# Differential attention: the causal mask of the second row block is added by VectorE in the pass that takes the maximum

## The chip, the cores and the metric

The kernel runs on one core of a Trainium2 chip. The metric is the device time of one execution in microseconds (us). TensorE multiplies matrices into PSUM, VectorE and ScalarE read PSUM and SBUF, GpSimd works on SBUF, and SyncE issues most of the transfers; each engine works through its own queue in order, and semaphores tie the queues together.

## What is computed

A decoder layer in three parts: differential attention, cross attention, and a mixture of experts. Only the first part is touched. Cut to what matters (B = 16 batches, S = 256 rows, H = 512, 32 heads of 16 in 8 groups of keys):

```
x = x + attn(layernorm(x))          # then cross attention, then the experts
q1, q2 = split(h @ wq.T);  k1, k2 = split(h @ wk.T);  v = h @ wv.T
q1, k1, q2, k2 = rope(...)          # each of 4 query heads shares a key head
causal = where(tril, 0.0, -1e30)
s1 = q1 @ k1.T * scale + causal;    a1 = softmax(s1)
s2 = q2 @ k2.T * scale + causal;    a2 = softmax(s2)
attn = (a1 - lam * a2) @ v * (1 - LAMBDA_INIT) @ wo.T
```

The two branches s1 and s2 are called br = 0 and 1 in the kernel. The softmax is computed with the maximum of each row of the masked scores taken off.

## The kernel before

The program is one block per part, one behind the other; the first is `differential_attention`. It works on half-heads h = 0 to 31: batch h // 2, and of its 32 heads one half, so 16 heads (4 groups of 4). The 256 rows of queries are two row blocks t of 128. Each half-head is worked on in six slots q, and `phases` runs over all half-heads and slots; every engine's queue is written out by its own `step(j, q)` in that order. There is no scheduler: what stands in `step` is the order.

The scores are computed twice. The first time is by query, only to find the maxima (`query_scores`, `query_masks`, `maxima`); the second time, one half-head later, is by key, with the negated maxima as two more rows of the contraction, and goes through the exponential (`key_scores`, `key_masks` L817, `exponentials` L552) into the weighted sum of the values (`weigh_values` L877). The change concerns the first time.

The scores by query of a half-head come in 12 items (`SCORES`), two per slot. An item fills two banks of PSUM, one per branch. Of each group of four heads, the first item (k % 3 == 0) is the first row block of all four heads: four pieces of 128 queries by 128 keys in a bank. The other two items are the second row block of two heads each: two pieces of 128 queries by 256 keys. So per half-head 4 items are of the first kind and 8 of the second, 256 of the second in all. Every piece is a matmul of L847. After the item's eight or four matmuls, TensorE adds the causal mask by four small matmuls of L858 (`query_masks`: the transposed mask `mask_t` against the identity `idb`, in halves of 64 rows), the last of which per bank raises `m_full`. VectorE then takes the maxima of a bank with one TENSOR_REDUCE over 512 elements (L673), which writes 4 maxima per row for an item of the first kind and 2 for the second into `mx`, and gives the bank back (`m_free`).

The banks come from a ring of three (`m_ps`, `MSLOTS`) that the items share with the projections of queries, keys and values (`project`, L779) and the output projection. `PLACE` lists which bank each use has. So an item waits for banks that were used one and a half items before.

The negated maxima of a half-head are made by `negate` (L683 and L685), which stands in VectorE's queue behind the last item of the half-head; TensorE then transposes them (`turn_max`, the row d_t<-d_nm of L762), ScalarE copies them out (L544) and SyncE places them for the scores by key.

Between the maxima VectorE's queue has, in the order of its `step`: `split` (L637, the low part of the transposed rows behind ScalarE's L510, on which the next projection waits), `negate`, the first item, `divide` (L695 to L702), `statistics` (L620, L624) and `normalise` (L630), `rope_products` (L646, L659 to L661, behind a projection), `residual` (L710), and the second item. TensorE's `step` has, in each half of a slot, the transposes or projections that are due, two scores by key with their masks, and an item; at its end the weighted sum and the transposes of L762.

Of the kernel before, what the change touches and what calls it, by code (L numbers as in the profile page):

```python
# [28 lines left out]
F32 = mybir.dt.float32  # L29
# [4 lines left out]
AX_X = mybir.AxisListType.X  # L34

P = 128
B, S, D = 16, 256, 512
# [3 lines left out]
REP = HEADS // GROUPS  # L41
HALF_H, HALF_G = HEADS // 2, GROUPS // 2
# [44 lines left out]
def flat(ap):  # L87

    return ap.rearrange("p a b -> p (a b)")
# [52 lines left out]
def differential_attention(nc, x, w_qkv, w_o, lambdas, rope, ident, causal, x1):  # L142
# [7 lines left out]
    ROWS = 3 * HD  # L150
    ITEMS = [("k", 0), ("k", 1), (0, 0), (0, 1), (1, 0), (1, 1)]
    PART = 2 * HD
    with ExitStack() as ctx:
        def sb(n, s, d):
            return ctx.enter_context(nc.sbuf_tensor("d_" + n, s, d))

        def ps(n):
            return ctx.enter_context(nc.psum_tensor("d_" + n, [P, 512], F32))

        def sem(n):  # L160
            return ctx.enter_context(nc.semaphore("d_" + n))
# [6 lines left out]
        idb = sb("idb", [P, P], BF16)  # L168
        mask = sb("mask", [P, 2, P], BF16)
        mask_t = sb("mask_t", [P, 2, P], BF16)  # L170
        rope_sb = sb("rope_sb", [P, NT, 2, HD], F32)
        lam_in = sb("lam_in", [P, 4, HD], F32)
        lam_pr = sb("lam_pr", [P, 2, HD], F32)
# [17 lines left out]
        q_st = sb("q_st", [P, SLOTS, HALF_H, S], F32R)  # L191
        k_st = sb("k_st", [P, 2, GROUPS, S], F32R)
        v_sb = sb("v_sb", [P, SLOTS, NT, GROUPS, 32], F32)
        mx = sb("mx", [P, 2, 2, HALF_H, NT], F32)
# [9 lines left out]
        m_ps = [ps(f"m{i}") for i in range(MSLOTS)]  # L204
# [3 lines left out]
        consts = sem("consts")  # L208
# [8 lines left out]
        m_full = [sem(f"m_full{i}") for i in range(MSLOTS)]  # L217
        m_free = [sem(f"m_free{i}") for i in range(MSLOTS)]
# [118 lines left out]
        def _(sp):  # L337
            for hi, _, of, lo, end, to in raw:
                n = hi.shape[2]
                sp.dma_start(to, of[:, lo * n:end * n]).then_inc(consts, 16)  # L340
            sp.dma_start(idf[:], ident).then_inc(consts, 16)
            sp.dma_start(rope_sb[:].rearrange("p t a d -> p (t a d)"), rope).then_inc(consts, 16)
            sp.dma_start(flat(lam_in[:]), lambdas).then_inc(consts, 16)
            sp.dma_start(raw_mask[0], causal).then_inc(consts, 16)
            for lo in (0, 64):
                sp.dma_start(raw_mask[1][lo:lo + 64, :], causal[64 - lo:P - lo, :]).then_inc(consts, 16)
                sp.dma_start(raw_mask[2][:, lo:lo + 64], causal[:, 64 - lo:P - lo]).then_inc(consts, 16)
# [21 lines left out]
            def stack_keys(n):  # L369
# [3 lines left out]
                for br in range(2):  # L373
                    for hb in range(2):
                        src = 64 * hb + PART * br
                        sp.dma_start(k_st[64 * br:64 * br + HD, n % 2, hb:GROUPS:2, :].bitcast(F32),
                                     k_tr[src:src + HD, :, :].bitcast(F32)).then_inc(k_stacked[n % 2], 16)
                        sp.dma_start(k_st[64 * br + HD:64 * br + HD + PART, n % 2, hb:GROUPS:2, :].bitcast(F32),
                                     k_tr[src:src + PART, :, :].bitcast(F32)).then_inc(k_stacked[n % 2], 16)

            def stack_queries(h):
# [4 lines left out]
                for br in range(2):  # L386
                    row = 64 * br
                    for hb in range(2):
                        src = 64 * hb + PART * br
                        sp.dma_start(q_st[row:row + PART, h % SLOTS, hb:HALF_H:2, :].bitcast(F32),  # L390
                                     q_tr[src:src + PART, :, :].bitcast(F32)).then_inc(q_stacked[h % SLOTS], 16)
                        sp.dma_start(q_st[row + PART:row + PART + HD, h % SLOTS, hb:HALF_H:2, :].bitcast(F32),
# [93 lines left out]
        @block.scalar  # L486
        def _(act):
            a = nc.scalar
            act.wait_ge(consts, 208)
            for hi, _, _, lo, end, of in raw:  # L490
                a.copy(flat(hi[:, lo:end, :]), of).then_inc(w_hi_done, 1)
            act.wait_ge(lam_step, 2)
# [94 lines left out]
        def _(dve):  # L587
            v = nc.vector
            v.memset(flat(rot_c[:]), 1.0).then_inc(fills_v, 1)
            dve.wait_ge(consts, 208)  # L590

            v.tensor_tensor(lam_pr[:], lam_in[:, 0:4:2, :], lam_in[:, 1:4:2, :], ALU.mult).then_inc(lam_step, 1)
            dve.wait_ge(lam_step, 1)
# [1 line left out]
            v.tensor_copy(idb[:], idf[:]).then_inc(fills_v, 1)  # L595
            v.tensor_copy(flat(mask[:]), o_sb[:, 0, 0:2 * P]).then_inc(fills_v, 1)
            dve.wait_ge(t_full[0], 1)
            v.tensor_copy(flat(mask_t[:]), t_ps[0][:, 0:2 * P]).then_inc(fills_v, 1)
            for k, (hi, low, _, lo, end, of) in enumerate(raw):
                dve.wait_ge(w_hi_done, k + 1)  # L600
                v.tensor_tensor(flat(low[:, lo:end, :]), of, flat(hi[:, lo:end, :]).bitcast(F32), ALU.subtract).then_inc(w_lo_done, 1)
# [61 lines left out]
            def maxima(scores):  # L663

                for h, k in scores:
                    if k == 0 and h >= 2:
                        dve.wait_ge(nm_ready, h - 1)
                    g, r = divmod(k, 3)
                    t, first, count = (0, REP * g, REP) if r == 0 else (1, REP * g + 2 * (r - 1), 2)
                    for br in range(2):  # L670
                        slot, u = PLACE["score", h, k, br]
                        dve.wait_ge(m_full[slot], u + 1)
                        v.tensor_reduce(mx[:, h % 2, br, first:first + count, t], m_ps[slot][:].rearrange("p (a k) -> p a k", a=count),  # L673
                                        AX_X, ALU.max).then_inc(m_free[slot], 1)

            def negate(h):

# [66 lines left out]
        def _(pe):  # L744
            mm = nc.tensor.matmul
            for s in range(PSLOTS):
                pe.nop().then_inc(p_free[s], 1)
            pe.wait_ge(consts, 208)
            nc.tensor.transpose(t_ps[0][:, 0:P], raw_mask[0], idf[:])
            nc.tensor.transpose(t_ps[0][:, P:2 * P], raw_mask[2], idf[:]).then_inc(t_full[0], 1)  # L750
            pe.nop().then_inc(t_full[1], 1)
# [79 lines left out]
            def query_scores(h, k):  # L831

                half, par, s = h % 2, h // 2 % 2, h % SLOTS
                gi, r = divmod(k, 3)
                if k == 0:
                    pe.wait_ge(q_stacked[s], (h // SLOTS + 1) * 128)
                    if half == 0:
                        pe.wait_ge(k_stacked[par], (h // 4 + 1) * 128 + 32)
                banks_ = [PLACE["score", h, k, br] for br in range(2)]
                for slot, u in banks_:  # L840
                    pe.wait_ge(m_free[slot], u + 1)
                t, first, count = (0, REP * gi, REP) if r == 0 else (1, REP * gi + 2 * (r - 1), 2)
                n = P * (t + 1)
                for a in range(count):
                    for br in range(2):
                        lo, hi = 64 * br, 64 * br + ROWS
                        mm(m_ps[banks_[br][0]][:, a * n:a * n + n], q_st[lo:hi, s, first + a, t * P:t * P + P],  # L847
                           k_st[lo:hi, par, half * HALF_G + gi, 0:n], start=(a == 0), stop=False, skip_group_check=True)

            def query_masks(h, k):  # L850

                count = REP if k % 3 == 0 else 2
                for turn in range(2):
                    for br in range(2):
                        slot, _ = PLACE["score", h, k, br]
                        lo = 64 * br
                        at = 512 // count - P + 64 * (br ^ turn)
                        ins = mm(m_ps[slot][:].rearrange("p (a k) -> p a k", a=count)[:, :, at:at + 64], mask_t[lo:lo + 64, turn, :],  # L858
                                 idb[lo:lo + 64, lo:lo + 64].unsqueeze(1).to_broadcast([64, count, 64]),
                                 start=False, stop=(turn == 1), skip_group_check=True)  # L860
                        if turn == 1:
                            ins.then_inc(m_full[slot], 1)
# [1412 lines left out]
def decoder_layer(nc, x, context, w_qkv, w_o, lambdas, router, weights, rope, ident, causal, rank, out):  # L2275
    def scratch(name, shape):
        return nc.dram_tensor(name + "_scratch", shape, F32, kind="Internal").ap()

    x1, x2, x3 = [scratch(f"x{i}", [B * S, D]) for i in (1, 2, 3)]
    xt = [scratch(f"xt{i}", [B * P, DC * S]) for i in range(2)]  # L2280
    logits = scratch("logits", [B * P, NT * 32])
    w_exp = scratch("w_exp", [E * P, EW])
    x_sorted, y_sorted = [scratch(n, [TILES * TE, D]) for n in ("x_sorted", "y_sorted")]
    with nc.semaphore("prepared") as prepared:
        differential_attention(nc, x, w_qkv, w_o, lambdas, rope, ident, causal, x1)
        cross_attention(nc, x1, context, router, ident, x2, x3, xt, logits, weights, w_exp, x_sorted, prepared)
        mlp(nc, x2, x3, xt, logits, rank, weights, w_exp, x_sorted, y_sorted, ident, causal, prepared, out)
# [68 lines left out]
```

## Time and profile before

| | us |
|---|---|
| median of 3 timed runs | 3455.82 (3438.89 to 3457.29) |
| the profiled execution, its time | 3445.72 |
| its span in the trace | 3443.6 |
| TensorE busy (matmuls) | 3127.0 (91%) |
| VectorE busy | 2074.9 (60%) |
| ScalarE busy | 1652.5 (48%) |
| GpSimd busy | 681.5 (20%) |

The time in the profile is that of one execution; matmuls are pipelined, so the duration of one is not what it costs, and the distance between starts tells more. Differential attention runs from the start to about 1290 us of the span, and there the work repeats every batch, that is every two half-heads. One whole repetition, from 736.45 to 811.19 us, is used below.

### The profile page before, as it was taken

Reading aid. Unit: us, or ns where it says so; the run is one execution under the profiler, and the core shown is the slowest. Engines: PE = TensorE matmul, PEld = TensorE weight load, DVE = VectorE, ACT = ScalarE, POOL = GpSimd, SP = SyncE. Lnnn points to the kernel's source line nnn. Section 1 sums busy time; section 2 is a strip of 40 time slices with the busy share of each in tenths; the row PEclk is TensorE's granted clock in tenths of the full one; section 3 lists DMA queues with packets and bytes.
Section 4 is the critical chain, followed back from the end, with each engine's and each line's share of the span. In section 5 each row is a group of like instructions: output and inputs, shape, how many; then the busy total and the mean of one; then the engine's idle time right before and its main releaser. Section 6 shows DMA issues by size and latency. Waiting matters only on the chain. (4 is left out here: it accounts for less than half of the span.)

```text
span 3443.6 us, 54208 instructions
## 1 busy us (share of the span) xinstructions
PE 3127.0 (91%) x20386; PEld 2148.2 (62%) x20386; DVE 2074.9 (60%) x3376; ACT 1652.5 (48%) x2781; POOL 681.5 (20%) x767
## 2 busy tenths in 40 slices
PE   4999999999999983888888887699999999999999
PEld 3666666666666641333333332588899999988887
DVE  3776776776777643666666664444566666555544
ACT  2455555555555541455555554333466666533332
POOL 1222222222222202222222211163000000011100
PEclk8999999999999995899999999899999999999999
DMA  4334434433433404777765551687366666676642
GB/s 108 61 74 83 79 68 85 80 68 76 83 75 71 79 26 121 228 226 230 198 181 167 149 155 64 228 318 248 145 240 241 246 238 248 232 257 208 213 154 74
DMA packets 288280, 527.06 MB, mean 153 GB/s; under 512 B 70408, under 2 KB 154120, under 8 KB 282904
## 3 DMA queue, kind: packets, MB, share of 16 engines
q1 hardware_dynamic: 217672, 356.46, 38.2%
q0 software_dynamic: 18416, 128.86, 10.2%
q10 hardware_dynamic: 51936, 38.28, 3.6%
q8 instruction: 167, 2.74, 0.3%
q14 instruction: 89, 0.73, 0.1%
HBM read 294.82 MB, written 130.55 MB: 124 GB/s over the span
## 5 line engine op out<-in xcount | busy, mean ns | idle before, releaser
L552 ACT ACTIVATE d_probs<-d_e 128x512 f32<-128x512 f32 x768 | 417.3, 596 | 422.4 <-PE d_e L825 280.0
L673 DVE TENSOR_REDUCE d_mx<-d_m 128x2 f32<-128x512 f32 (+1 forms) x768 | 493.3, 684 | 163.0 <-PE d_m L858 162.0
L2026 DVE TENSOR_TENSOR f_w_lo<-f_raw,f_w_hi 128x1536 fp32r<-128x1536 f32 (+1 forms) x205 | 350.0, 1707 | 271.2 <-ACT f_w_hi L1972 271.1
L1382 DVE TENSOR_REDUCE c_mx<-c_m 128x1 f32<-128x512 f32 x512 | 329.0, 679 | 191.4 <-PE c_m L1512 191.3
L1298 ACT ACTIVATE c_probs<-c_e 128x512 f32<-128x512 f32 x512 | 289.7, 599 | 212.0 <-PE c_e L1557 196.1
L2219 PE MATMUL f_bank<-f_xh,f_w_hi 128*128 128x512 f32 (+2 forms) x1640 | 341.5, 330 | 22.6 <-DVE f_w_lo L2026 20.3
L1972 ACT CAST f_w_hi<-f_raw 128x1536 fp32r<-128x1536 f32 (+1 forms) x205 | 295.6, 1442 | 125.1 <-PE f_bank L2237 111.4
L2219 PE MATMUL f_bank<-f_xh,f_w_lo 128*128 128x512 f32 (+2 forms) x1640 | 338.7, 329 | 0.0
L2219 PE MATMUL f_bank<-f_xl,f_w_hi 128*128 128x512 f32 (+2 forms) x1640 | 338.3, 328 | 0.0
L2219 PEld LDWEIGHTS f_bank<-f_xh,f_w_hi 128*128 128x128 f32 (+1 forms) x1640 | 263.1, 184 | 56.8 <-issue 23.0
L1512 PE MATMUL c_m<-c_k_st,c_q_st 96*128 96x512 f32 x512 | 251.3, 497 | 28.7 <-DVE c_mx L1382 20.7
L2219 PEld LDWEIGHTS f_bank<-f_xh,f_w_lo 128*128 128x128 f32 (+1 forms) x1640 | 259.1, 185 | 27.7
L2219 PEld LDWEIGHTS f_bank<-f_xl,f_w_hi 128*128 128x128 f32 (+1 forms) x1640 | 259.0, 185 | 27.7
L1557 PE MATMUL c_e<-c_q_st,c_k_st 98*128 98x512 f32 x512 | 222.7, 448 | 55.6 <-ACT c_probs L1298 28.9
L2001 ACT CAST f_h_hi<-f_h 128x512 fp32r<-128x512 f32 (+2 forms) x205 | 102.3, 499 | 332.7 <-DVE f_h L2175 332.7
L2237 PE MATMUL f_bank<-f_w_hi,f_h_hi 128*128 128x512 f32 (+1 forms) x586 | 229.5, 392 | 1.5 <-DVE f_acc L2049 1.5
L2237 PE MATMUL f_bank<-f_w_lo,f_h_hi 128*128 128x512 f32 (+1 forms) x586 | 229.2, 391 | 0.0
L2237 PE MATMUL f_bank<-f_w_hi,f_h_lo 128*128 128x512 f32 (+1 forms) x586 | 228.2, 389 | 0.0
L1512 PEld LDWEIGHTS c_m<-c_k_st,c_q_st 96*128 96x128 f32 x512 | 101.8, 199 | 197.9 <-DVE c_mx L1382 134.6
L811 PE MATMUL d_e<-d_q_st,d_k_st 50*128 50x512 f32 x768 | 193.8, 499 | 32.1 <-ACT d_probs L552 30.1
L847 PE MATMUL d_m<-d_k_st,d_q_st 48*128 48x128 f32 (+1 forms) x2048 | 203.0, 296 | 11.1 <-DVE d_mx L673 7.7
L877 PE MATMUL d_o<-d_probs,d_v_sb 128*32 128x512 f32 x1536 | 210.2, 621 | 0.0
(195 smaller groups left out, 4894.2 us busy)
## 6 DMA issues: line engine op xcount, KB each, us to landing
f_raw<-weights_in SPq DMA_DIRECT2D x88, 768.0 KB, 5.3
d_q_st<-d_q_tr SPq DMA_DIRECT2D x128, 256.0 KB, 5.6
x_sorted_scratch<-c_zrow ACTq DMA_DIRECT2D x6, 3328.0 KB, 11.2
f_rows_in<-x_sorted_scratch SPq DMA_DIRECT2D x78, 256.0 KB, 3.1
y_sorted_scratch<-f_acc SPq DMA_DIRECT2D x78, 256.0 KB, 2.4
d_x_sb<-x_in SPq DMA_DIRECT2D x64, 256.0 KB, 4.6
d_q_st<-d_q_tr SPq DMA_DIRECT2D x128, 128.0 KB, 5.3
c_q_st<-c_qh SPq DMA_DIRECT2D x128, 128.0 KB, 3.4
```

What stands on the lines that cost most here:

```text
L552: a.activation(probs[:, g % PSLOTS, gi, :], e_ps[e % 2][:], ACT.Exp, scale=HD ** -0.5).then_inc(e_free[e % 2], 1)
L673: v.tensor_reduce(mx[:, h % 2, br, first:first + count, t], m_ps[slot][:].rearrange("p (a k) -> p a k", a=count), AX_X, ALU.max).then_inc( ...
L847: mm(m_ps[banks_[br][0]][:, a * n:a * n + n], q_st[lo:hi, s, first + a, t * P:t * P + P], k_st[lo:hi, par, half * HALF_G + gi, 0:n], start ...
L877: ins = mm(o_ps[to:to + 32, :], v_sb[:, h // 2 % SLOTS, kt, h % 2 * HALF_G + 2 * gp + g2, :], probs[:, g % PSLOTS, 2 * g2 + br, :], start= ...
L1298: a.activation(probs[:, ps_, j, :], e_ps[s][:], ACT.Exp, scale=XROWS ** -0.5).then_inc(e_free[s], 1)
L1382: v.tensor_reduce(mx[:, i:i + 1], m_ps[s][:], AX_X, ALU.max).then_inc(m_free[s], 1)
L1512: mm(m_ps[s][:], q_st[0:96, slot, h, c * P:c * P + P], k_st[0:96, slot, h, :], start=True, stop=True).then_inc(m_full[s], 1)
L1557: mm(e_ps[s][:], k_st[0:98, slot, 4 * t + j, c * P:c * P + P], q_st[0:98, slot, 4 * t + j, :], start=True, stop=True).then_inc(e_full[s], 1)
L1972: a.copy(w_of(w_hi, u), raw_of(u)).then_inc(w_hi_done, 1)
L2026: v.tensor_tensor(w_of(w_lo, u), raw_of(u), w_of(w_hi, u).bitcast(F32), ALU.subtract).then_inc(w_lo_done, 1)
L2219: ins = mm(dst, w[:, col:col + u.width], x[:, at % 2, c, 0:u.tokens], start=(m == 0), stop=(m == len(parts) - 1))
L2237: ins = mm(y_of(u.kind, u.n, t)[:], part[0:u.width, s, t * P:t * P + P], w[0:u.width, at:at + D], start=(u.first and m == 0), stop=(u.last ...
```

## The change

For the second row block, TensorE no longer adds the mask. The last score matmul of each branch raises `m_full`. VectorE, in place of one TENSOR_REDUCE per bank, issues for each of the bank's two pieces a `tensor_tensor_reduce`: it adds `mask_w` (128 x 256 in SBUF, zeros for the first 128 keys and the causal mask for the other 128) to the 256 scores of a row, writes the sum back to the same place in PSUM, and leaves the maximum of the sum in `mx`. The bank is given back by the second. The first row block is as before. `mask_w` is filled by one more constant load of SyncE and one small memset of VectorE, so that the count for the constants goes from 208 to 224.

```diff
+            sp.dma_start(mask_w[:, P:S], causal).then_inc(consts, 16)
...
+            v.memset(mask_w[:, 0:P], 0.0)
...
-                        v.tensor_reduce(mx[:, h % 2, br, first:first + count, t], m_ps[slot][:].rearrange("p (a k) -> p a k", a=count),
-                                        AX_X, ALU.max).then_inc(m_free[slot], 1)
+                        if t == 0:
+                            v.tensor_reduce(mx[:, h % 2, br, first:first + count, t],
+                                            m_ps[slot][:].rearrange("p (a k) -> p a k", a=count),
+                                            AX_X, ALU.max).then_inc(m_free[slot], 1)
+                            continue
+                        for a in range(count):
+                            half = m_ps[slot][:, a * S:a * S + S]
+                            ins = v.tensor_tensor_reduce(half, half, mask_w[:], 1.0, LOWEST, ALU.add, ALU.max,
+                                                         mx[:, h % 2, br, first + a, t:t + 1])
+                        ins.then_inc(m_free[slot], 1)
...
-                           k_st[lo:hi, par, half * HALF_G + gi, 0:n], start=(a == 0), stop=False, skip_group_check=True)
+                        slot = banks_[br][0]
+                        ins = mm(m_ps[slot][:, a * n:a * n + n], q_st[lo:hi, s, first + a, t * P:t * P + P],
+                                 k_st[lo:hi, par, half * HALF_G + gi, 0:n], start=(a == 0), stop=(t == 1), skip_group_check=True)
+                        if t == 1 and a == count - 1:
+                            ins.then_inc(m_full[slot], 1)
...
             def query_masks(h, k):
-                count = REP if k % 3 == 0 else 2
+                if k % 3:
+                    return
```

On VectorE, behind the products of the first key projection of a batch, there stood a bank pair of the first kind, then one of the second:

```order
L660 TENSOR_TENSOR d_rot_s<-d_m,d_rope_sb 128x16x8
L661 TENSOR_TENSOR d_rot_s<-d_m,d_rope_sb 128x16x8
L673 TENSOR_REDUCE d_mx<-d_m 128x4 x2
L673 TENSOR_REDUCE d_mx<-d_m 128x2 x2
L695 RECIPROCAL d_rec<-d_t 128x16
```

At the same place there now stands (ISA is the new operation; its second row writes the maximum):

```order
L664 TENSOR_TENSOR d_rot_s<-d_m,d_rope_sb 128x16x8
L665 TENSOR_TENSOR d_rot_s<-d_m,d_rope_sb 128x16x8
L678 TENSOR_REDUCE d_mx<-d_m 128x4 x2
L684 ISA d_m,d_mx<-d_m,d_mask_w 128x256
L684 ISA d_mx 128x1
```

The last two rows come four times, twice per bank, before the RECIPROCAL: one operation of the code is two instructions, and one reduce has become four.

On TensorE, an item of the second kind between the scores by key and the weighted sum stood so:

```order
L811 MATMUL d_e<-d_q_st,d_k_st 128x512 x2
L825 MATMUL d_e<-d_idb,d_mask 128x4x64 x4
L847 MATMUL d_m<-d_k_st,d_q_st 128x256 x4
L858 MATMUL d_m<-d_idb,d_mask_t 128x2x64 x4
L877 MATMUL d_o<-d_probs,d_v_sb 32x512 x4
```

and now so:

```order
L823 MATMUL d_e<-d_q_st,d_k_st 128x512 x2
L837 MATMUL d_e<-d_idb,d_mask 128x4x64 x4
L860 MATMUL d_m<-d_k_st,d_q_st 128x256 x4
L892 MATMUL d_o<-d_probs,d_v_sb 32x512 x4
L774 MATMUL d_t<-d_idf,d_tok 128x128 x4
```

The four mask matmuls of the item are gone, 256 times in the program; no other row of any engine has changed its place.

## Rows read from the trace of the kernel before

**Rows 1.** Windows: stretch, length, busy (instructions) of PE, PEld, DVE, ACT, POOL; PEclk, DMA, GB/s
```profile
736.45:811.19 74.74, 71.68 (x622) 46.75 (x618) 53.06 (x108) 41.08 (x78) 17.80 (x22) 1.00 0.40 77
```

**Rows 2.** Waits, 736.4 to 811.1: who <- for whom: us in total, times, longest
```profile
DVE d_mx L673 <- PE d_m L858: 9.6, 12, 2.0
...
DVE d_tr_lo L637 <- ACT d_tr_hi L510: 6.4, 4, 2.5
...
PE d_e L811 <- ACT d_probs L552: 1.3, 2, 0.9
...
PE d_t L762 <- DVE d_nm L685: 0.8, 1, 0.8
```

**Rows 3.** Groups by form, TensorE, 0 to 1300: shapes xcount | busy us, mean ns
```profile
L858 PE MATMUL d_m<-d_idb,d_mask_t 64*128 64x128 bf16 x1024 | 77.2, 226 | 0.0
```

**Rows 4.** Timeline, TensorE: start, us of the merged piece, what [idle before <-releaser]
```profile
742.95 0.48 PE L847 MATMUL d_m<-d_k_st,d_q_st 48*128 48x256 f32 x4
743.27 0.29 PE L858 MATMUL d_m<-d_idb,d_mask_t 64*128 64x128 bf16 x4
743.49 1.20 PE L779 MATMUL d_m<-d_wo_hi,d_tr_hi 128*128 128x512 f32 x4
```

**Rows 5.** Timeline, TensorE and (last row) ScalarE, behind three items of the batch
```profile
755.32 0.94 PE L779 MATMUL d_m<-d_wq_hi,d_tr_hi 128*128 128x384 f32 x4
...
782.17 0.49 PE L811 MATMUL d_e<-d_q_st,d_k_st 50*128 50x512 f32 x2 [0.95 <-ACT d_probs L552]
...
789.58 0.50 PE L811 MATMUL d_e<-d_q_st,d_k_st 50*128 50x512 f32 x2
...
788.35 1.08 ACT L552 ACTIVATE d_probs<-d_e 128x512 f32<-128x512 f32 x2 [0.94 <-PE d_e L825]
```

**Rows 6.** VectorE: timeline pieces, then groups by form of the batch (mean ns)
```profile
740.50 0.25 DVE L624 BATCH_NORM_AGGREGATE d_mv<-d_stats 128x2 f32<-128x6 f32 x2
...
743.59 1.29 DVE L673 TENSOR_REDUCE d_mx<-d_m 128x2 f32<-128x512 f32 x2 [0.74 <-PE d_m L858]
...
770.15 0.69 DVE L659 TENSOR_TENSOR d_rot_c<-d_m,d_rope_sb 128x512 f32<-128x512 f32 x1 [1.67 <-PE d_m L779]
770.76 0.41 DVE L660 TENSOR_TENSOR d_rot_s<-d_m,d_rope_sb 128x256 f32<-128x256 f32 x1
771.09 0.41 DVE L661 TENSOR_TENSOR d_rot_s<-d_m,d_rope_sb 128x256 f32<-128x256 f32 x1
...
L673 DVE TENSOR_REDUCE d_mx<-d_m 128x2 f32<-128x512 f32 x32 | 20.5, 684 | 6.4 <-PE d_m L858 6.4
...
L702 DVE TENSOR_TENSOR d_part<-d_t,d_rec 128x256 f32<-128x256 f32 x8 | 3.4, 424 | 0.3
...
L624 DVE BATCH_NORM_AGGREGATE d_mv<-d_stats 128x2 f32<-128x6 f32 x2 | 0.2, 166 | 0.1
```

**Rows 7.** Timeline, VectorE and (last row) TensorE, at two places of the batch
```profile
754.52 0.69 DVE L637 TENSOR_TENSOR d_tr_lo<-d_t,d_tr_hi 128x512 fp32r<-128x512 f32 x1 [0.74 <-ACT d_tr_hi L510]
...
763.44 0.29 DVE L646 COPY d_v_sb<-d_m 128x128 f32<-128x128 f32 x1 [0.30 <-PE d_m L779]
...
764.47 1.29 DVE L673 TENSOR_REDUCE d_mx<-d_m 128x2 f32<-128x512 f32 x2
765.86 0.20 DVE L683 TENSOR_SCALAR d_nm<-d_mx 128x64 fp32r<-128x64 f32 x1
766.08 0.23 DVE L685 SCALAR_TENSOR_TENSOR d_nm<-d_mx,d_nm 128x64 fp32r<-128x64 f32 x1
...
767.02 0.33 PE L762 MATMUL d_t<-d_idf,d_nm 128*128 128x128 f32 x1
```

**Rows 8.** Timeline, SyncE's queue: the last of the constant loads
```profile
7.18 0.63 SPq L347 DMA_DIRECT2D d_o_sb<-causal_in  x1
```

**Rows 9.** Timeline, TensorE, at the start and the end of the stage
```profile
76.26 1.12 PE L847 MATMUL d_m<-d_k_st,d_q_st 48*128 48x128 f32 x8 [0.88 <-DVE d_mx L673]
...
1222.31 0.50 PE L811 MATMUL d_e<-d_q_st,d_k_st 50*128 50x512 f32 x2 [0.95 <-ACT d_probs L552]
```

More of the change, by code:

```diff
@@ L152, in differential_attention @@
     PART = 2 * HD
+    LOWEST = -3e38
     with ExitStack() as ctx:
@@ L170, in differential_attention @@
         mask_t = sb("mask_t", [P, 2, P], BF16)
+        mask_w = sb("mask_w", [P, S], F32)
         rope_sb = sb("rope_sb", [P, NT, 2, HD], F32)
@@ L488, in _ @@
             a = nc.scalar
-            act.wait_ge(consts, 208)
+            act.wait_ge(consts, 224)
             for hi, _, _, lo, end, of in raw:
@@ L589, in _ @@
             v.memset(flat(rot_c[:]), 1.0).then_inc(fills_v, 1)
-            dve.wait_ge(consts, 208)
+            dve.wait_ge(consts, 224)
             v.tensor_tensor(lam_pr[:], lam_in[:, 0:4:2, :], lam_in[:, 1:4:2, :], ALU.mult).then_inc(lam_step, 1)
@@ L747, in _ @@
                 pe.nop().then_inc(p_free[s], 1)
-            pe.wait_ge(consts, 208)
+            pe.wait_ge(consts, 224)
             nc.tensor.transpose(t_ps[0][:, 0:P], raw_mask[0], idf[:])
@@ L846, in query_scores @@
                         lo, hi = 64 * br, 64 * br + ROWS
-                        mm(m_ps[banks_[br][0]][:, a * n:a * n + n], q_st[lo:hi, s, first + a, t * P:t * P + P],
-                           k_st[lo:hi, par, half * HALF_G + gi, 0:n], start=(a == 0), stop=False, skip_group_check=True)
+                        slot = banks_[br][0]
[3 more added lines that the diff above has]
+                            ins.then_inc(m_full[slot], 1)
             def query_masks(h, k):
-                count = REP if k % 3 == 0 else 2
+                if k % 3:
+                    return
                 for turn in range(2):
@@ L855, in query_masks @@
                         slot, _ = PLACE["score", h, k, br]
[L856 to L859, printed above, removed]
+                        lo, at = 64 * br, 64 * (br ^ turn)
+                        ins = mm(m_ps[slot][:].rearrange("p (a k) -> p a k", a=REP)[:, :, at:at + 64], mask_t[lo:lo + 64, turn, :],
+                                 idb[lo:lo + 64, lo:lo + 64].unsqueeze(1).to_broadcast([64, REP, 64]),
                                  start=False, stop=(turn == 1), skip_group_check=True)
```

## The prediction, made before the change was run

> **What bounds the kernel now.** I read the windows first, then the waits, then the timeline of one batch. The kernel has three stages; the change touches only the first, differential attention, from the start to about 1290 us. There the work repeats every two half-heads (one batch), and from 736.45 to 811.19 us stands one whole repetition: of 74.74 us TensorE is busy 71.68 and VectorE 53.06; the granted clock is 1.00, the 2.4 GHz level [rows 1]. So TensorE sets the pace and VectorE has 21.7 us of idle time per batch. The waits of that stretch say the same from the other side [rows 2]: VectorE waits 9.6 us for score banks and 6.4 us for ScalarE's casts; TensorE itself waits for VectorE once, 0.8 us, before it transposes the maxima, and twice for ScalarE's exponentials, 1.3 us. What TensorE no longer does is therefore gained, unless it then runs into one of those chains, and what VectorE does more is free until it makes TensorE wait. The later stages start behind the end of this one, so a gain or loss moves them as a whole.
>
> **What is removed from TensorE.** Each item of the second row block (two banks, four score matmuls of 256 columns) loses four mask matmuls. The form with 64x128 occurs 1024 times in the stage [rows 3]: 256 items, 16 of them per batch. Its mean of 226 ns is not its price, since the four overlap. The price is read from starts: the masks begin at 743.27 and the next work of TensorE at 743.49 [rows 4], 0.22 us per item; with the masks gone the next work can start where they did. All 256 would give 56 us.
>
> Not all of it arrives. In the batch I went through what follows each of the 16 items. Three stand ahead of a start that something else sets [rows 5, 7]: the projection at 755.32 follows VectorE's subtraction, which runs from 754.52 to 755.21; the key scores at 782.17 wait 0.95 us for ScalarE's exponentials; and those at 789.58 follow the two exponentials that start at 788.35 and take 1.08. The other thirteen flow into work that was ready: 13 x 0.22 = 2.86 us per batch, 45.8 us for 16 batches. At the end of the stage, where no projections are left, nearly every pair of key scores waits for ScalarE, as at 1222.31 [rows 9], and at its very start TensorE waits for the banks; I take 3 us off for both: **43 us**.
>
> **What VectorE gets.** For each such bank one TENSOR_REDUCE over 512 elements goes, and two passes over 256 elements come (a score half from PSUM plus the mask from SBUF, written back to PSUM, with the running maximum), each followed by a small instruction of its own that writes the maximum, 128x1. So four instructions stand for one, 512 times. The trace has no such operation; its nearest rows bound it.
> - Now: two reduces together take 1.29 us and one alone 0.684 [rows 6], so the second starts 0.60 us after the first. A bank costs 0.60.
> - Low end: L660 and L661, which read 256 elements from PSUM and a table from SBUF, start 0.33 us apart [rows 6]; I call that 0.34 with the write to PSUM. The smallest back-to-back pair, two aggregates 128x2, takes 0.25 together and 0.166 alone, so 0.08 apart [rows 6]. A bank is 2 x (0.34 + 0.08) = 0.84, that is +0.24.
> - High end: nothing overlaps. 2 x (0.424 + 0.166) = 1.18 [rows 6], that is +0.58.
>
> Below nothing is excluded: the elements stay 512 per bank at one rate and the instructions grow fourfold. I take 0.90, +0.30, nearer the low end because its rows are nearest in form (in the high end the second instruction of each pair would never overlap, which no pair of this engine here shows); the extra 0.06 stands for the write into PSUM, which no row here has. Per item that is 0.60 us, per batch 9.6: VectorE goes from 53.1 to 62.7 us in a batch that shortens to about 72. It fits, at 87%.
>
> One rule of the Trainium skill speaks against the change: "VectorE: DVE Perf Modes", section "The DRAIN you can't avoid", says that the next operation of this engine does not start until the pipeline of the one before has emptied, and its rules for authors say to keep the number of operations small. The pairs of reduces at 0.60 against 0.684 show at least the reported ends overlapping. Were the rule to hold up to those ends, the price would be the high end, 1.18, and the result the first rival below.
>
> **Where the longer VectorE makes TensorE wait.** VectorE works in order, so an item's excess E (0.60; low 0.48, high 1.16) delays all behind it until the next idle gap takes it up. Most gaps in the batch are 0.5 to 2.5 us and clear one item at once; the ring of three banks needs a bank back only about an item and a half later. Two places are tight [rows 7]. First, the subtraction at 754.52 has a gap of 0.74 ahead of it, of which TensorE's own advance takes 0.22: 0.52 is left, so E of 0.60 costs 0.08 (low 0, high 0.64). Second, the negation of the maxima: one item's excess runs into a gap of only 0.30 before 763.44, the next item comes straight behind and has 0.10 of gap, so the negated maxima, ready at 766.31, come 2E - 0.40 later, while TensorE takes them at 767.02, or 0.22 sooner after the change: slack 0.49. E of 0.60 costs 0.31 (low 0.07, high 1.43). With the banks themselves (nothing, at the high end some 0.3) I get 0.4 us per batch, low 0.1, high 2.4; times 16: **6 us**, low 2, high 38.
>
> The rest is small. The fourth constant load of the mask adds one issue to SyncE's queue, about 0.6 us each [rows 8], ahead of the last loads for which all engines wait; with the one small memset, **1 us**. The arrival of the scores itself needs no new wait: the same semaphore is raised by the last score matmul in place of the last mask.
>
> Sum: 43 - 6 - 1 = **36 us gained**; with the low price 40, with the high price 4. The profiled execution takes 3445.72 us, of which its span is 3443.6; against it that is 3409.7. The three timed runs have a median of 3455.82 and go from 3438.89 to 3457.29. I set the sum against the middle of the four, between 3445.72 and 3455.82, which is 3450.8: **3415 us**.
>
> **The rivals.**
> *The price is near the high end.* Then VectorE is busy 53.1 + 18.6 = 71.6 us of a batch of 72, every gap is used up, and the gain is eaten at the two tight places and at the banks: 3447 us. For it: two instructions of every four are tiny, and tiny ones are all fixed cost. Against it: pairs of this engine overlap [rows 6].
> *VectorE becomes the bound, and the kernel is slower.* The point from which this decides is an excess of 1.18 us per item, 53.1 + 16 x 1.18 = 72, which is a bank price of 1.19. The mechanism would be a pass that streams at half rate because it reads and writes the same bank of PSUM. 256 more elements cost 0.28 (0.69 for 512 in L659 against 0.41 for 256 in L660 [rows 6]); 0.28 more in each of the two passes of a bank makes it 0.84 + 0.56 = 1.40, an item +1.60 and VectorE's batch 78.7 us of pure work. Gaps that ScalarE sets, 6.4 us [rows 2], cannot all close: with none to a quarter of VectorE's 21.7 us of idle time left, a batch takes 79 to 84 us, +4 to +9 against now, +65 to +150 in all, about 3550. Nothing in the trace excludes it, since no row writes PSUM from VectorE.
> By the Trainium skill ("Vector Engine (DVE) Microarchitecture Reference", section "7. Points that are easy to get wrong") two-source operations with an accumulator run at half rate when both sources are fp32 in SBUF; here one lies in PSUM, so the rule as written does not apply, and no run here shows it either way.
> *The masks are mostly hidden.* TensorE's freed time falls into waits for the exponentials more often than in the batch I read. If half the items lose their 0.22, 28 - 6 - 1 leaves 21 us: 3430.
>
> That the masks would not go is excluded by the order of instructions: 256 groups of four are missing, and nothing else moved.
>
> **How the numbers follow.** Forecast 0.52, price near the high end 0.20, slower by VectorE 0.20, mostly hidden 0.08. A measurement tells some 0.5% (17 us) from no change. Faster by more than that: most of the forecast (0.48), half of the hidden case, a little of the first rival: 0.55. Slower: 0.20. Within: 0.25. The range takes in the forecast with its bounds (43 us below the fastest run of before is 3396), the hidden case and the first rival with some loss (to 3480); it leaves out the slower case.
>
> **What would show it.** In the profile after: mask matmuls of the 64x128 form gone, and next work at the end of the score matmuls; two passes with their two writes at about 0.90 us per bank from start to start; VectorE at some 62 us per batch of 72, TensorE still near 96% busy; the wait of TensorE for the negated maxima grown by some 0.3 us per batch. I am wrong if a bank costs over 1.1 us, if TensorE's waits for score banks appear in the steady part, or if its waits for the exponentials take up the 2.9 us.

## The result

The changed kernel takes 3434.75 us (median of 20 runs) against 3454.22 us of the kernel before (20 runs): a ratio of 0.9948, 95% interval 0.9937 to 0.9959. That is 19.5 us faster. The direction is the one that was predicted, and 3434.75 lies between the bounds of 3396 and 3480, but it is 20 us above the forecast of 3415: the gain is about half of the 36 us that the working promised.

One repetition of the work, the counterpart of [rows 1] (the columns are the same), and waits in it, most of which answer to [rows 2]:

```profile
653.25:726.43 73.18, 69.77 (x556) 44.82 (x554) 57.67 (x205) 41.09 (x79) 17.82 (x22) 1.00 0.39 78
```

```profile
DVE d_tr_lo L641 <- ACT d_tr_hi L513: 8.0, 5, 3.3
...
DVE d_m L684 <- PE d_m L860: 3.8, 7, 1.6
...
DVE d_mx L678 <- PE d_m L873: 2.2, 2, 1.7
...
PE d_e L823 <- ACT d_probs L555: 1.5, 2, 1.1
...
PE d_t L774 <- DVE d_nm L697: 0.8, 1, 0.8
...
PE d_m L791 <- DVE d_tr_lo L641: 0.2, 1, 0.2
```

A batch has gone from 74.74 to 73.18 us, 1.56 us less, where 2.86 less 0.4 were expected. TensorE is still busy for 95% of it and waits hardly longer than before: the maxima cost it the same 0.8 us, the exponentials 1.5 in place of 1.3. VectorE has 4.6 us more work per batch, not 9.6, and 15.5 us of idle time. So neither a wait nor VectorE has swallowed the missing 0.9 us per batch.

Where it is shows in the rows that answer to [rows 4], TensorE at the same place of the program:

```profile
732.34 0.50 PE L823 MATMUL d_e<-d_q_st,d_k_st 50*128 50x512 f32 x2
732.68 0.39 PE L837 MATMUL d_e<-d_idb,d_mask 64*128 64x256 bf16 x4
732.83 0.48 PE L860 MATMUL d_m<-d_k_st,d_q_st 48*128 48x256 f32 x4
733.24 0.96 PE L791 MATMUL d_m<-d_wo_hi,d_tr_hi 128*128 128x512 f32 x3
```

Before, the projection began 0.54 us after the first score matmul of the item (742.95 to 743.49), with the masks beginning at 0.32. Now it begins after 0.41 (732.83 to 733.24), not after 0.32. An item frees 0.13 us, not 0.22: the 0.09 us between the two stays, now behind the scores.

That holds at all items but one. When all TensorE starts of one batch of the two traces are lined up (before from 673, after from 664 us), the lead of the changed kernel grows in steps of 0.12 to 0.15 us, at 15 of 16 items, and it loses such a step again at three waits, so that 12 of 16 are left. The four others are the three places of [rows 5] and one more: a second projection behind VectorE's subtraction. The waits above show one of the two with 0.2 us.

### The profile page after: what moved, and what is told of

It reads as the page before. It is cut to its first block and busy times, and to the rows that moved or that the text cites. A ratio compares the mean times of both kernels' runs of the same rounds, so it can differ in the third digit from the quotient of the medians.

```text
span 3431.7 us, 53698 instructions
## 1 busy us (share of the span) xinstructions
PE 3106.8 (91%) x19362; PEld 2122.0 (62%) x19362; DVE 2148.9 (63%) x4913; ACT 1653.8 (48%) x2781; POOL 682.1 (20%) x767
## 5 line engine op out<-in xcount | busy, mean ns | idle before, releaser
L684 DVE CUSTOM_DVE_ANT_0 d_m<-d_m,d_mask_w 128x256 f32<-128x256 f32 x1024 | 402.8, 456 | 67.0 <-PE d_m L860 65.5
```

The source lines that it names most:

```text
L684: ins = v.tensor_tensor_reduce(half, half, mask_w[:], 1.0, LOWEST, ALU.add, ALU.max, mx[:, h % 2, br, first + a, t:t + 1])
```

## The price of a step on TensorE

The table gives the distance from the start of one piece of TensorE's work to the start of the next, as the median over about four batches of the trace of before and two of after (us; masks and scores come in pairs that start together, one per branch).

| from | to the same kind | to work on other rows or columns |
|---|---|---|
| projection, 512 columns | 0.230 | 0.326 (scores by key) |
| transpose | 0.109 | 0.203 (scores by key) |
| weighted sum, groups of four | 0.453 | 0.543 (transpose) |
| small mask, 64x128 | 0.067 | 0.150 (transpose) |
| large mask, 64x256 | 0.122 | 0.203 (transpose) |
| scores by query, 256 columns | 0.123 (its masks, on the same rows) | 0.210 (transpose, after the change) |

The last column is longer by 0.08 to 0.10 us in each row. An item before cost 0.123 + 0.067 + 0.150 = 0.340 us from its last pair of scores to the next work; now it costs 0.210. The difference is the 0.13. In the code, scores and masks work on rows 0 to 63 and 64 to 127 apart, one half per branch, while transposes and projections use all 128 rows, and the weighted sums 32 columns each: scores followed by their own masks pay nothing extra, and what comes last before work on other rows pays.

It is not the kind of work as such that costs. Transposes and projections are two kinds that both use all 128 rows, and between them stands no such step, as here in the changed kernel:

```profile
712.22 0.66 PE L774 MATMUL d_t<-d_idf,d_o_sb 128*128 128x128 f32 x4
712.63 1.16 PE L791 MATMUL d_m<-d_wq_hi,d_tr_hi 128*128 128x512 f32 x4
713.64 1.08 PE L791 MATMUL d_m<-d_wq_lo,d_tr_hi 128*128 128x512 f32 x4
```

From the first of four transposes to the projection there are 0.41 us, less than 4 x 0.109 = 0.44. The step behind a first start is longer than usual whatever came before, so the table, which counts to the first start, does not hold the whole price. From the last transpose to the first projection matmul and on to the second, the medians are 0.03 and 0.32 us, together about 0.109 + 0.230, as if nothing had changed. From scores by query they are 0.21 and 0.34: some 0.2 us more than 0.12 + 0.23. The masks of before paid as much behind them (0.15 and 0.34, against 0.07 + 0.23), so the 0.13 stays as it is.

The Trainium skill has a rule for that: "TensorEngine Tiling (Array Packing)", section "Key Properties", says that a change of the tiling mode, unlike a change of tile within it, drains the engine. The traces agree with it: 0.08 to 0.10 us to the first start where the rows or columns in use change, and nothing between transposes and projections, where they do not; the page gives no figure. That draining is what takes the time is the page's word, and no run here shows it.

## The clock

A second thing the sum did not contain. Three stretches of the changed kernel, around one of the places where the granted clock is low (columns as in [rows 1]):

```profile
644.00:648.40 4.40, 3.26 (x31) 2.04 (x33) 2.59 (x8) 3.52 (x8) 0.96 (x2) 1.00 0.00 0
648.40:651.80 3.40, 3.40 (x17) 1.61 (x9) 1.46 (x8) 1.89 (x5) 0.33 (x1) 0.50 0.06 15
651.80:655.00 3.20, 3.19 (x24) 2.33 (x24) 1.87 (x8) 2.26 (x4) 0.00 (x0) 1.00 0.02 5
```

For 3.4 us the clock is 0.50, the 1.2 GHz level, and what TensorE did just before is wait twice:

```profile
644.57 0.63 PE L774 MATMUL d_t<-d_idf,d_attn 128*128 128x128 f32 x4 [0.39 <-ACT d_q_tr L540]
...
647.02 0.33 PE L774 MATMUL d_t<-d_idf,d_nm 128*128 128x128 f32 x1 [0.75 <-DVE d_nm L697]
```

Between 130 and 1200 us every such fall of both kernels starts 0.3 to 1.4 us behind the start of this transpose of the maxima. The kernel before has 4 of them there, one in four batches; the changed one has 6, one in two or three, though the two waits are as long as before. A batch with a fall takes 74.37 to 74.67 us instead of 73.20; before it was 76.12 instead of 74.74. So over the 13 batches from 166 to 1142 us (before; after 167 to 1125), the gain is 17.8 us: some 20 from the items, less 6.5 - 4.2 = 2.3 for falls.

## The experiments

Each kernel's batch is taken from its own trace, between two transposes of the maxima without a fall of the clock between them; for the last two kernels, where most batches have a fall, that is the shortest batch. "First part" is when TensorE's work of differential attention ends. The ratio is to the kernel before, on the same chip.

| kernel | batch, us | falls 130 to 1200 us | end of first part | ratio, 95% interval |
|---|---|---|---|---|
| before | 74.73 | 4 | 1291.3 | |
| changed | 73.20 | 6 | 1270.0 | 0.9948 (0.9937 to 0.9959) |
| e1_no_second_mask | 73.23 | 5 | 1271.3 | 0.9960 (0.9944 to 0.9976) |
| e2_passes_and_masks | 74.75 | 3 | 1289.9 | 1.0021 (1.0008 to 1.0033) |
| e3_masks_twice | 76.22 | 1 | 1311.8 | 1.0055 (1.0038 to 1.0072) |
| e4_negate_first | 72.90 | 0 | 1259.8 | 0.9922 (0.9906 to 0.9938) |
| e5_before_negate_first | 74.37 | 0 | 1279.9 | 0.9967 (0.9954 to 0.9980) |
| e6_all_masks_vector | 74.13 | 12 | 1302.7 | 1.0047 (1.0032 to 1.0061) |
| e7_all_vector_negate_first | 73.79 | 10 | 1295.9 | 1.0027 (1.0014 to 1.0040) |

The first part's end is read beside the ratio because the later parts, whose code is the same everywhere, do not last equally long: from the end of the first part to the end of TensorE's work in the second it takes 869 us in the profile of before, 876 in that of the changed kernel, and up to 883 in the others. What sets that is open, so a difference of the whole of less than about 7 us is not put down to the edit here.

**e1: TensorE's part alone.** The changed kernel with one reduce per bank, as before, so that no engine adds the mask to the maxima of the second row block:

```diff
...
-                            ins = v.tensor_tensor_reduce(half, half, mask_w[:], 1.0, LOWEST, ALU.add, ALU.max,
-                                                         mx[:, h % 2, br, first + a, t:t + 1])
...
+                        v.tensor_reduce(mx[:, h % 2, br, first:first + count, t], m_ps[slot][:].rearrange("p (a k) -> p a k", a=count),
+                                        AX_X, ALU.max).then_inc(m_free[slot], 1)
...
-                v.tensor_scalar(nm[:, :, 0, :].bitcast(F32R), m3, -1.0, None, ALU.mult).then_inc(nm_hi_done, 1)
+                v.tensor_scalar(nm[:, :, 0, :].bitcast(F32R), m3, -0.9, None, ALU.mult).then_inc(nm_hi_done, 1)
...
```

> The mask of the second row block is left out of the maxima on both engines: TensorE as after the change, VectorE as before it (one reduce per bank); the maxima are taken times 0.9 so that the exponentials stay finite. Steady batch before 74.73 us, after 73.19. Theory H (hand-over): an item frees only 0.13 us of TensorE, because the step from the last matmul of an item to the next work keeps about 0.09 us whoever is last; VectorE's longer passes cost next to nothing. H expects a steady batch of 73.0 to 73.2 us and a ratio to before of 0.993 to 0.995. Theory V: an item frees 0.22 us and VectorE's longer passes take about half of it back. V expects 71.9 to 72.3 us and a ratio near 0.988.

Two of its transposes of the maxima, one batch apart:

```profile
316.88 0.33 PE L766 MATMUL d_t<-d_idf,d_nm 128*128 128x128 f32 x1
...
390.11 0.33 PE L766 MATMUL d_t<-d_idf,d_nm 128*128 128x128 f32 x1
```

73.23 us, within 0.03 of the changed kernel's 73.20, with VectorE's work as light as before. So the gain of 1.5 us per batch is all that TensorE's part has to give, and VectorE's longer passes take nothing of it. Theory V, which has the prediction's own price of an item, falls. A batch of e1, lined up with one of before in the same way, gains at the same 15 items and loses at the same three waits, so these losses are not the work of the longer passes either. The ratio came out a little above H's band, 0.9960; its interval covers the changed kernel's.

**e2: VectorE's part alone.** The kernel before, its four masks kept, with the new passes (and the fourth load) in place of the reduce.

> VectorE's part alone: its new passes as after the change, and TensorE's four masks as before, so that the mask is added twice. H expects VectorE's 0.34 us more per item (4 passes from start to end 1.63 against 1.29) to go into its idle time: steady batch 74.7 to 74.9 us, ratio 1.000 to 1.001. V expects the lengthening to cost about 1 us per batch: 75.6 to 76 us, ratio about 1.005.

```profile
319.43 0.33 PE L774 MATMUL d_t<-d_idf,d_nm 128*128 128x128 f32 x1
...
394.18 0.33 PE L774 MATMUL d_t<-d_idf,d_nm 128*128 128x128 f32 x1
```

74.75 us against 74.73: in the steady part the 512 times four instructions are hidden completely. The whole came out 0.21% longer, above H's 0.1%, but in the two profiles the first part ended 1.4 us earlier than in the kernel before: there the excess lies in the parts that the edit does not touch. Why they took longer is open.

**e3: four masks more.** The kernel before with the masks of the second row block issued twice:

```diff
-                for turn in range(2):
+                turns = [0, 1] if count == REP else [0, 1, 0, 1]
+                for n, turn in enumerate(turns):
...
```

> The kernel before with the four masks of every item of the second row block issued twice (the mask counts double), VectorE as before. It prices four masks without the hand-over. H expects 0.13 us for each item that nothing else covers: steady batch 76.3 to 76.8 us, +25 to +33 us, ratio 1.007 to 1.010. V expects 0.22 us per item: 77.6 to 78.2 us, +46 to +55 us, ratio 1.013 to 1.016.

```profile
476.21 0.33 PE L762 MATMUL d_t<-d_idf,d_nm 128*128 128x128 f32 x1
...
552.43 0.33 PE L762 MATMUL d_t<-d_idf,d_nm 128*128 128x128 f32 x1
```

1.49 us more per batch, the mirror image of the 1.53 less of the change. Both theories had it too high, since I let 13 to 16 items pay: at 0.13 it is eleven to twelve. At 0.22 and 12 items it would have been 2.6. The first part's end moved by 20.5 us; the whole by 0.55%, below H's band as well, helped by three falls fewer.

**e4: the wait that the falls follow.** The changed kernel with the negation ahead of the subtraction (`split`) in VectorE's queue:

```diff
                 before = slot_before(j, q)
+                if q == 3 and live(j + 1):
+                    negate(j + 1)
                 if rows_turned(*before):
                     n, k = rows_turned(*before)
                     split("x", n, k, splits("x", n))
...
-                if q == 3 and live(j + 1):
-                    negate(j + 1)
```

> The changed kernel with VectorE's negation of the maxima put ahead of the subtraction that waits for ScalarE, in the slot where both stand. In the changed kernel TensorE waits 0.75 us once per batch for the negated maxima, and each time that its granted clock falls to the 1.2 GHz level for 3.4 us it does so right behind that wait (7 times between 100 and 1200 us, against 4 before). If the wait goes and the falls with it: steady batch 72.4 to 72.6 us, ratio to before 0.989 to 0.991. If the wait goes and the falls stay: ratio 0.990 to 0.992. If the delayed subtraction makes the next projection wait as long: batch 73.2 us, ratio 0.995 as the changed kernel.

TensorE's waits from 100 to 1200 us (columns as in [rows 2]) in the changed kernel, and then in e4:

```profile
PE d_e L823 <- ACT d_probs L555: 24.3, 36, 1.1
PE d_t L774 <- DVE d_nm L697: 11.4, 16, 0.8
```

```profile
PE d_e L823 <- ACT d_probs L555: 32.3, 51, 1.1
...
PE d_t L774 <- DVE d_nm L697: 1.1, 2, 0.7
```

And two of its transposes of the maxima, one batch apart:

```profile
316.26 0.33 PE L774 MATMUL d_t<-d_idf,d_nm 128*128 128x128 f32 x1
...
389.16 0.33 PE L774 MATMUL d_t<-d_idf,d_nm 128*128 128x128 f32 x1
```

The wait for the maxima is gone, but 8 of its 10 us come back as waits for the exponentials: the batch is only 0.30 us shorter, 72.90, not the 0.6 to 0.8 that I expected. All the falls of the steady part are gone. The first part ends 10.2 us earlier than in the changed kernel, and the ratio is 0.9922, against 0.9948 of the changed kernel: this kernel is the fastest of all, though the two intervals just touch. The move needs no other change.

**e5: the same edit to the kernel before.**

> The kernel before with VectorE's negation ahead of the subtraction, as in the changed kernel with it (steady batch 72.90 us, no fall of the granted clock between 130 and 1200 us). If the falls hang on the wait for the negated maxima, whatever the masks do: no falls in the steady part, batch 74.3 to 74.5 us against 74.74, ratio to before 0.995 to 0.998; the change itself is then worth 1.4 to 1.6 us per batch with equal clocks on both sides. If the falls hang on how busy TensorE is with masks: still some 4 falls.

```profile
465.93 0.33 PE L762 MATMUL d_t<-d_idf,d_nm 128*128 128x128 f32 x1
...
540.30 0.33 PE L762 MATMUL d_t<-d_idf,d_nm 128*128 128x128 f32 x1
```

No fall here either: with the masks or without, the falls go when this wait goes. How many falls the wait brings is another matter; with the wait as it was there are 4 before, 6 after and 1 in e3. The batch is 74.37 us. With no falls on either side the change is worth 74.37 - 72.90 = 1.47 us per batch, and the first part's end moves by 1279.9 - 1259.8 = 20.1 us: the cleanest measure of the change in these runs.

**e6: the first row block's masks go to VectorE too.** No mask by query stays on TensorE; a bank of the first kind takes four passes over 128 keys.

```diff
...
+                        n = P * (t + 1)
                         for a in range(count):
-                            half = m_ps[slot][:, a * S:a * S + S]
-                            ins = v.tensor_tensor_reduce(half, half, mask_w[:], 1.0, LOWEST, ALU.add, ALU.max,
+                            half = m_ps[slot][:, a * n:a * n + n]
+                            ins = v.tensor_tensor_reduce(half, half, mask_w[:, S - n:S], 1.0, LOWEST, ALU.add, ALU.max,
...
-                        query_masks(*scores[g2])
```

> The changed kernel with the first row block's masks moved to VectorE as well (four passes over 128 keys per bank; TensorE adds no mask by query at all). H: behind the last score matmul of such an item came 0.117 + 0.122 + 0.203 = 0.44 us to the next work of TensorE; without masks its own 128 columns and the hand-over, 0.15 as behind four small masks, so 0.29 us per item, 8 items per batch, a quarter lost to waits: 1.7 us per batch, steady batch 71.3 to 71.8, ratio to before 0.985 to 0.989. VectorE gets some 0.8 us per item, 57.7 to about 64 us per batch. Rival: at 90% VectorE is late with the banks and the maxima, batch 72.6 us or more, ratio 0.993 or above.

A clear miss: slower than before. Its shortest batch:

```profile
625.83:699.96 74.13, 69.13 (x524) 44.19 (x522) 62.49 (x316) 41.14 (x79) 17.87 (x22) 1.00 0.39 77
```

VectorE is busy for 84%, not 90, and TensorE has less work than in the changed kernel (69.1 against 69.8 us), yet the batch is 0.9 us longer. The rival was right, at a lower load than it named. Its timeline shows where TensorE is held up:

```profile
652.48 0.56 PE L856 MATMUL d_m<-d_k_st,d_q_st 48*128 48x128 f32 x8
652.97 1.06 PE L888 MATMUL d_o<-d_probs,d_v_sb 128*32 128x512 f32 x8
653.96 0.50 PE L819 MATMUL d_e<-d_q_st,d_k_st 50*128 50x512 f32 x2
654.30 0.40 PE L833 MATMUL d_e<-d_idb,d_mask 64*128 64x256 bf16 x4
654.76 0.50 PE L856 MATMUL d_m<-d_k_st,d_q_st 48*128 48x256 f32 x4
```

From the key masks to the next scores by query there are 0.46 us, where the changed kernel above has 0.15 (732.68 to 732.83): an item of the first kind now keeps VectorE for 2.1 us in place of 1.28, and the items behind it need the banks of the ring. VectorE at that time is at the first bank of the item of 652.48:

```profile
653.97 0.33 DVE L680 CUSTOM_DVE_ANT_0 d_m<-d_m,d_mask_w 128x128 f32<-128x128 f32 x1
...
654.22 0.33 DVE L680 CUSTOM_DVE_ANT_0 d_m<-d_m,d_mask_w 128x128 f32<-128x128 f32 x1
654.47 0.14 DVE L680 DVE_READ_ACCUMULATOR2_ANT d_mx<- 128x1 f32 x1
```

The last write of the bank's four maxima ends at 654.61, and the next scores by query, which use this bank again, start at 654.76. The list of waits hardly lists this, since the modelled ends of the matmuls cover the gap. Added up over the batch by the kind of work that each step leads to, the steps to scores by query are 1.6 us longer than in the changed kernel, those to scores by key and projections 1.0 and those to transposes 0.2: more than the 1.9 us of steps to the masks that are gone. The rest of the loss is the clock: with 0.99 us at the transpose of the maxima, a fall follows in most batches, and the mean batch is 75.4 us.

**e7: e6 with the negation first.**

> All masks by query on VectorE and the negation ahead of the subtraction. If both gains add: steady batch 71.0 to 71.5 us, no falls of the clock in the steady part, ratio to before 0.982 to 0.987. If VectorE at 90% makes TensorE wait: batch 72.4 us or more, ratio 0.991 or above.

The gains do not add. The negation's wait is gone, but a wait of the same length for the exponentials stands at the same place:

```profile
434.63 0.50 PE L819 MATMUL d_e<-d_q_st,d_k_st 50*128 50x512 f32 x2 [0.72 <-ACT d_probs L555]
```

Nine of the ten falls follow it. The shortest batch is 73.79 us, 0.9 longer than e4's.

## Why the prediction came out twice too large

- **What bounds the kernel, and what the change does there: right.** TensorE sets the pace of the first part; the later parts moved with it; VectorE's added work disappears in its idle time (e1, e2).
- **The price of an item, 0.22 us: the step that failed.** "With the masks gone the next work can start where they did" took the start of the masks for the end of the scores. Masks, on the same rows, may follow the last scores at 0.12 us, other work only at 0.21 (the table). What an item frees is 0.13 us. With 0.13 in the same sum, 13 x 0.13 = 1.69 us per batch, 27 in all, less 3, 6 and 1: 17 us, near the 19.5 measured. This one term is 13 x 0.09 x 16 = 18.7 us, a little more than the 16.5 that were missing. None of the three signs of being wrong that the prediction named appeared: it gave this term none. The trace of before had what was needed: the masks follow each other at 0.067 us, and the last is followed by the transpose at 0.150.
- **The places that gain nothing: right,** all three of [rows 5]; the sum missed a fourth, the second subtraction, so that twelve items pay and not thirteen, 2 us in all.
- **VectorE's price, 0.90 us per bank: too high, as was its low end.** The passes of one item:

```profile
642.57 0.42 DVE L684 CUSTOM_DVE_ANT_0 d_m<-d_m,d_mask_w 128x256 f32<-128x256 f32 x1
...
642.91 0.14 DVE L684 DVE_READ_ACCUMULATOR2_ANT d_mx<- 128x1 f32 x1
642.91 0.47 DVE L684 CUSTOM_DVE_ANT_0 d_m<-d_m,d_mask_w 128x256 f32<-128x256 f32 x1
643.29 0.14 DVE L684 DVE_READ_ACCUMULATOR2_ANT d_mx<- 128x1 f32 x1
643.29 0.47 DVE L684 CUSTOM_DVE_ANT_0 d_m<-d_m,d_mask_w 128x256 f32<-128x256 f32 x1
643.67 0.14 DVE L684 DVE_READ_ACCUMULATOR2_ANT d_mx<- 128x1 f32 x1
643.67 0.47 DVE L684 CUSTOM_DVE_ANT_0 d_m<-d_m,d_mask_w 128x256 f32<-128x256 f32 x1
```

  The small instruction starts with the next pass and costs it some 0.04 us: passes follow at 0.38 us, a bank is 0.76 against 0.60, and an item ends 1.62 us after it began instead of 1.29. E is 0.33, not 0.60. The high end was rightly set aside, but the reason given, that no pair of this engine runs without overlap, was too strong: L683 and L685 of [rows 7], with a wait between them in the code, do. A pass that reads and writes the same bank of PSUM follows another 0.05 us later than the 0.33 of [rows 6], the small instruction included, so the rival of half rate falls.
- **The waits it causes, 6 us: too high.** The negation keeps its slack, as the formula gives with the smaller E (2 x 0.33 - 0.40 = 0.26, below 0.49). Nothing is left in the steady part: the second subtraction loses its 0.13 us in e1 too, where VectorE's work is as light as before, so that loss belongs to TensorE's part.
- **What was not in the sum: the clock,** 2.3 us over 13 batches. It and the missing thirteenth item take about what the waits gave back. That they nearly cancel is luck; without it the first term would not account for the miss so closely.
- **The rivals.** The masks being mostly hidden gave 3430 us, closer than the forecast, but closer by luck, since the mechanism is wrong: not half of the items gained nothing; twelve of 16 gained a little over half. The rule of the Trainium skill that I weighed ("VectorE: DVE Perf Modes", "The DRAIN you can't avoid"), read as holding up to the reported ends, would have made a bank 1.18; the trace has the next pass starting 0.34 us after one that reports 0.42. The same section goes on to say that an operation which is not held starts earlier; I had left that out, and the trace shows such an earlier start.

## What to carry to other kernels

The price of work that is taken away is not the distance from its start to the next start: compare, in the same trace, how the work ahead of it is followed by each kind of neighbour, since whatever stands last before a change of the rows in use pays for that change. A busy share says how much room an engine has, not whether it gives buffers back in time: VectorE at 79% cost TensorE nothing; at 84%, with longer holds of a ring of three banks, the change cost more than it saved. And a short wait that TensorE repeats in each batch is worth a look at the granted clock right behind it: one step moved in another engine's queue took away all the falls of the steady part.

## What the runs showed that I had not expected

- A change of the rows or columns that TensorE's work uses puts the next start 0.08 to 0.10 us later, for all six pairs of the table; from transposes to projections, which use the same rows, there is no such step.
- In the kernel before and in the changed one the granted clock falls behind a wait of 0.75 us that follows one of 0.39, for 3.4 us and at a cost of 1.2 to 1.5 us, but not every time: with the same waits every fourth batch before, every second or third after, twice in the 13 batches of e2. What decides that was not settled.
- On VectorE the instruction that writes the running maximum starts at the same time as the next pass, and a pass over 128 keys follows another at 0.25 us, one over 256 at 0.38 (e6 and above), so by an estimate from these two about half of a pass over 128 is a fixed cost (0.25 less the 0.13 for 128 more).
